# A decoder of four layers on one core: its long convolution as matmuls against diagonal matrices

**Profiler page.** How to read it: one execution, slowest core, us unless ns; L and a number is a source line. 1 busy time by engine, 2 the same in 40 slices (tenths; PEclk the granted TensorE clock), 3 DMA queues, 4 the chain that set the end, 5 groups by cost and what they waited for, 6 DMA issues and landing times. The chain is left out here.

```text
span 741.7 us, 13986 instructions
## 1 busy us (share of the span) xinstructions
PE 580.1 (78%) x5667; PEld 441.4 (60%) x5668; DVE 497.1 (67%) x1108; ACT 305.5 (41%) x550; POOL 167.6 (23%) x106
## 2 busy tenths in 40 slices
PE   4887896238998968657899979897987788888744
PEld 2355464226787845536778868675865466765522
DVE  4488677676668577755684473949456687639875
ACT  3455443114344426424323344453234343336446
POOL 3001102201223210040222232535125253400000
PEclk9999999567999979968999999999988899999955
DMA  8011000000131130100122213443003320000000
GB/s 341 35 35 53 2 3 1 1 0 22 44 106 44 43 114 2 44 1 1 43 85 87 85 43 86 115 112 87 1 1 86 78 67 2 2 2 2 2 0 30
DMA packets 17302, 35.40 MB, mean 48 GB/s; under 512 B 1747, under 2 KB 12118, under 8 KB 16982
## 3 DMA queue, kind: packets, MB, share of 16 engines
q1 hardware_dynamic: 17238, 34.50, 15.6%
HBM read 25.58 MB, written 0.52 MB: 35 GB/s over the span
## 5 line engine op out<-in xcount | busy, mean ns | idle before, releaser
L595 PE MATMUL score<-parts 128*128 128x512 f32 x576 | 160.4, 416 | 10.6 <-DVE pw L1251 4.5
L1251 DVE TENSOR_TENSOR pw<-score,pT 128x512 f32<-128x512 f32 x96 | 65.9, 688 | 89.7 <-ACT pT L1481 89.5
L595 PEld LDWEIGHTS score<-parts 128*128 128x128 f32 x576 | 105.0, 195 | 30.8 <-DVE parts L1235 4.7
L1481 ACT ACTIVATE pT<-score 128x512 f32<-128x512 f32 x96 | 57.2, 597 | 158.8 <-PE score L595 158.7
L595 PEld LDWEIGHTS ptb<-moe,pw 128*128 128x128 f32 x768 | 100.4, 195 | 8.7 <-issue 2.4
L595 PE MATMUL ptb<-moe,pw 128*128 128x128 f32 x768 | 102.0, 278 | 0.0
L1578 POOL TENSOR_TENSOR parts<-moe,parts 128x512 fp32r<-128x512 f32 (+1 forms) x32 | 59.3, 1854 | 159.0 <-ACT parts L1469 159.0
L1543 POOL TENSOR_TENSOR rstd<-ve,mhalf 128x4 f32<-128x4 f32 x28 | 29.0, 1037 | 276.1 <-DVE ve L1048 276.1
L1415 ACT ACTIVATE pw<-pw 128x1024 f32<-128x1024 f32 x40 | 42.3, 1057 | 73.9 <-DVE pw L984 73.8
L1409 ACT ACTIVATE pT<-ptb 128x512 f32<-128x512 f32 x80 | 43.6, 594 | 46.1 <-PE ptb L753 45.9
L601 PE MATMUL unit<-sA,y 128*128 128x128 f32 x96 | 20.1, 349 | 49.4 <-DVE y L1054 34.2
(11 more groups left out here) (211 smaller groups left out, 895.5 us busy)
## 6 DMA issues: line engine op xcount, KB each, us to landing
moe<-in_w SPq DMA_DIRECT2D x16, 768.0 KB, 4.4
vb<-km SPq DMA_DIRECT2D x64, 128.0 KB, 2.4
moe<-in_w SPq DMA_DIRECT2D x16, 384.0 KB, 3.3
moe<-in_w3qkv SPq DMA_DIRECT2D x1, 1536.0 KB, 6.5
sB<-in_packB SPq DMA_DIRECT2D x1, 1024.5 KB, 9.1
sA<-in_packA SPq DMA_DIRECT2D x1, 899.5 KB, 4.8
km<-in_wf SPq DMA_DIRECT2D x1, 768.0 KB, 4.1
x<-in_x SPq DMA_DIRECT2D x2, 256.0 KB, 4.1
```

The source lines that it names most:

```text
L595: return nc.tensor.matmul(o, l, r, start=first, stop=last, **kw)
L1251: v.tensor_tensor(pr[:, k % 4, :], score[k % 2][:, 512:1024], sg[:, k % 2, :], ALU.mult)\
L1481: a_.activation(sg[:, k % 2, :], score[k % 2][:, 0:512], ACT.Silu).then_inc(silued, 1)
```

**Old kernel.**

| | us |
|---|---|
| median of three runs | 745.52 |
| profiled execution, its own time | 743.53 |
| its span | 741.7 |
| TensorE busy | 580.1 (78%) |
| VectorE busy | 497.1 (67%) |
| ScalarE busy | 305.5 (41%) |
| GpSimd busy | 167.6 (23%) |
| convolution on VectorE, half 0 | 132.22 to 137.2 |
| convolution on VectorE, half 1, other steps between | 153.76 to 166.6 |
| transposes of its result, half 0 and half 1 | 1.11 and 1.11 |
| taps ready | 52.4 |
| first expert product | 171.39 |

**Task.**

```python
def _L1_attn_ref(x, delta, alpha, beta, gamma, omega):
    seq_len = x.shape[0]                       # 16
    p = jax.nn.sigmoid(delta)
    q = 1.0 - p * jax.nn.sigmoid(alpha)
    t = jnp.arange(seq_len, dtype=x.dtype)
    kernel = p * beta * jnp.exp(t[None, None, :] * jnp.log(q))
    k = jnp.einsum('dnl,dn->dl', kernel, gamma * scale)
    residual = x * omega
    # out[l, :, d] = sum over j <= l of k[d, j] * x[l - j, :, d], by FFT
    ...
    return jax.nn.silu(jnp.transpose(out, (2, 0, 1)) + residual)

x = x + _L0_ffn_ref(_layernorm(x), ...)
x = x + _L1_attn_ref(_layernorm(x), ...)       # the convolution
x = x + _L1_xattn_ref(_layernorm(x), ctx_1024, ctx_1024, ...)
x = x + _L1_ffn_ref(_layernorm(x), ...)        # 8 experts
```

**Patch.** The sum over taps is moved from VectorE to TensorE. GpSimd makes sixteen diagonal matrices from the taps (identity times tap, 2048 columns) once the taps are there. For each tile of 128 tokens TensorE adds up, in PSUM, the turned rows shifted by l steps as the stationary operand times diagonal matrix l; the result comes out with tokens on partitions, so there is no transpose of it. Tile t has 2t + 2 matmuls, of 128 or 64 output rows (tile 0 has 3): 21 in half 0, 52 in half 1. Each schedule step `conv` now has its own PSUM bank (two tiles for half 0, one for half 1), and ScalarE applies SiLU to each; VectorE then adds the result to x from SBUF. In half 1 the four `conv` steps stand in the schedule between the projections, the scores, the output product and the last norm of half 0.

```diff
@@ -103,7 +103,7 @@
 NF = {1: F1 // P, 2: F2 // P}
 
 
-AFTER = {1: ("o", A0), 2: ("o", X0), 3: ("f0",), 4: ("cv",), 5: ("o1", 1), 8: ("o2",), 9: ("o1", 2), 13: ("o", X3)}
+AFTER = {1: ("o", A0), 2: ("o", X0), 3: ("f0",), 5: ("o1", 1), 8: ("o2",), 9: ("o1", 2), 13: ("o", X3)}
 EPS = {7: 1e-6}
 FROM_Y = (7, 10)
 
@@ -399,6 +399,7 @@
 
         qf, p1, p1T, ycv = km[:, 4, :], km[:, 5, :], km[:, 6, :], km[:, 7, :]
         sg = pT
+        diag = vb[:, HB:HB + 4, :].rearrange("p b (l d) -> p (b l) d", d=D)
 
         qraw = [km[:, :, 512 * (G % 2):512 * (G % 2) + QN] for G in range(4)]
         kraw = [km[:, :, 512 * (G % 2) + QN:512 * (G % 2) + 2 * QN] for G in range(4)]
@@ -778,10 +779,25 @@
                     read(pe, "lo3")
                     read(pe, ("lnT", 2, c))
                     to_tokens(("f0", c), weff[:, :], yT, c)
-                elif kind == "cv":
-                    c, = args
-                    pe.wait_ge(convact, c + 1)
-                    turn_tiles(("cv", c), lambda i: oT[:, (HT * c + i) * P:(HT * c + i + 1) * P])
+                elif kind == "conv":
+                    c, part = args
+                    each, key = HT // (2 * (c + 1)), ("conv", c, part)
+                    u = new(key)
+                    if part == 0:
+                        pe.wait_ge(diag_set, 2)
+                        read(pe, ("lnT", 3, c))
+                    for i in range(each):
+                        t, o = HT * c + each * part + i, i * P
+                        if t == 0:
+                            mm(u[0:S, o:o + P], ycv[:, 0:S], diag[:, 0, :])
+                            mm(u[S:P, o:o + P], ycv[:, S:P], diag[:, 0, :], True, False)
+                            m = mm(u[S:P, o:o + P], ycv[:, 0:S], diag[:, 1, :], False, True)
+                            continue
+                        mm(u[:, o:o + P], ycv[:, t * P:(t + 1) * P], diag[:, 0, :], True, False)
+                        mm(u[S:P, o:o + P], ycv[:, 0:S], diag[:, 2 * t + 1, :], False, False)
+                        for l in range(1, 2 * t + 1):
+                            m = mm(u[:, o:o + P], ycv[:, t * P - l * S:(t + 1) * P - l * S], diag[:, l, :], False, l == 2 * t)
+                    m.then_inc(unit_full, 1)
                 elif kind == "qkv1":
                     n, c = args
                     pe.wait_ge(ld_b, 16)
@@ -1033,6 +1049,8 @@
                     elif L == 12:
                         for t in ts:
                             read(dve, ("o3", t))
+                    elif L == 4:
+                        dve.wait_ge(conv_added, c + 1)
                     elif L:
                         read(dve, AFTER[L] + (c,))
                     else:
@@ -1080,7 +1098,13 @@
                     c, = args
                     add_x(("f0", c), c, 2)
                 elif kind == "cv":
-                    add_x(("cv", args[0]), args[0])
+                    c, = args
+                    for part in range(2 * (c + 1)):
+                        read(dve, ("conv", c, part))
+                    dve.wait_ge(x_biased, nth("bias", 2, c) + 1)
+                    read(dve, ("f0", c))
+                    xs = x[:, HT * c:HT * (c + 1), :].rearrange("p t d -> p (t d)")
+                    v.tensor_tensor(xs, oT[:, half(c)], xs, ALU.add).then_inc(conv_added, 1)
                 elif kind == "o2":
                     add_x(("o2", args[0]), args[0])
                 elif kind == "lora":
@@ -1140,23 +1164,6 @@
                         link(v.tensor_reduce(kl[:, 0:16], spread(kg[:, 1, :, :], [[1, 16], [16, 16]]), AX.X, ALU.add))
 
                         v.tensor_tensor(kl[:, 0:1], kl[:, 0:1], Bc("omega"), ALU.add).then_inc(tapped, 1)
-                elif kind == "conv":
-
-                    c, part = args
-                    t0, t1 = c * HALF, (c + 1) * HALF
-                    taps = HB * (c + 1)
-                    if part == 0:
-                        dve.wait_ge(tapped, 1)
-                        read(dve, ("lnT", 3, c))
-                        link(v.tensor_scalar(oT[:, t0:t1], ycv[:, t0:t1], kl[:, 0:1], None, ALU.mult))
-                    for l in range(max(4 * part, 1), 4 * part + 4):
-                        o = max(t0, l * S)
-                        ins = v.scalar_tensor_tensor(oT[:, o:t1], ycv[:, o - l * S:t1 - l * S], kl[:, l:l + 1],
-                                                     oT[:, o:t1], ALU.mult, ALU.add)
-                        if l < taps - 1:
-                            link(ins)
-                        else:
-                            ins.then_inc(conv, 1)
                 elif kind == "qkv1":
                     n, c = args
                     key = ("v1", n, c)
@@ -1438,10 +1445,12 @@
                     else:
                         act.wait_ge(tap_arg, 1)
                         a_.activation(kg[:, 0, :, :], kg[:, 0, :, :], ACT.Exp).then_inc(tap_exp, 1)
-                elif kind == "conv" and args[1] == 2 * args[0] + 1:
-                    c = args[0]
-                    act.wait_ge(conv, c + 1)
-                    a_.activation(oT[:, half(c)], oT[:, half(c)], ACT.Silu).then_inc(convact, 1)
+                elif kind == "conv":
+                    c, part = args
+                    key, n = ("conv", c, part), HALF // (2 * (c + 1))
+                    full(act, key)
+                    o = HALF * c + n * part
+                    done(a_.activation(oT[:, o:o + n], bank(key)[:, 0:n], ACT.Silu), key)
                 elif kind == "qkv1":
                     n, c = args
                     for nm, dst in (("q", qf), ("k", kT)):
@@ -1560,6 +1569,11 @@
                         pool.wait_ge(row_rcp, g - nth("S", A3, 0) + 1)
                         p3 = pw[:, g % 3, :].rearrange("p (h k) -> p h k", k=S)
                         p_.tensor_tensor(p3, p3, spread(rc[:, g % 4, :], [[1, 16], [0, S]]), ALU.mult).then_inc(normed, 1)
+                elif kind == "taps" and args[0] == 2:
+                    pool.wait_ge(tapped, 1)
+                    for h in range(2):
+                        p_.tensor_tensor(diag[:, 8 * h:8 * h + 8, :], spread(A("ident"), [[0, 8], [1, D]]),
+                                         spread(kl[:, 8 * h:8 * h + 8], [[1, 8], [0, D]]), ALU.mult).then_inc(diag_set, 1)
                 elif kind == "o2":
 
                     c, = args
```

More of the change, by code:

```diff
@@ L483, in bass_decoder_kernel @@
         sig_exp, pq_done, log_q, tap_arg, tap_exp = (sem(n) for n in ("sig_exp", "pq_done", "log_q", "tap_arg", "tap_exp"))
-        conv = sem("conv")
-        convact = sem("convact")
+        diag_set = sem("diag_set")
+        conv_added = sem("conv_added")
         gate_arg, gate_exp = sem("gate_arg"), sem("gate_exp")
```

**After the run.** The edit cost 1.2% of the run time.

The kernel after takes 755.57 us (median of 10 runs, 751.52 to 757.88) beside 745.61 us for the kernel before (10 runs, 742.90 to 749.46): ratio 1.0115, 95% interval 1.0089 to 1.0141. So it is slower by 1.2%, about 8.6 us (6.6 to 10.5), where 0.3% faster was forecast. The two medians alone lie 9.96 us apart. The profiled execution has a span of 754.4 us (before 741.7).

The account below looks back on a forecast made before the run. The prediction took a chain of small steps, with TensorE mostly idle, to set the time between layer 0's last cross-attention pair and the first expert product. Terms -1 -0.5 -1.3 +0.8 gave -2 us: 743.5 us, range 738 to 749.

Parts of the forecast that it names:

- the products that make the diagonal matrices: GpSimd near 55 us, where it is idle: two products making the diagonals, forecast at twice 2.8 us.
- disturbed VectorE work: VectorE beside GpSimd's making of the diagonals near 55 us: at most 1 us disturbed.
- the one term to the slow side: The +0.8 us in the forecast sum of -1 -0.5 -1.3 +0.8 us.
- The convolution's stretch: Layer 0's last cross-attention pair to the first expert product, which was forecast at 170 to 172 us, about unchanged.
- the low-rank product: TensorE, behind half 0's convolution, until now at 138.84 us: starts up to 1 us sooner and runs fast.
- the chain of half 0: Half 0's convolution matmuls end near 138 us, which brings the chain forward by 1 to 2 us.
- work on TensorE from those turns: Half 1, from about 148 us: 4 us of projections, 15.1 us of convolution, 2.3 us of small products.
- the clock stay high in half 1: TensorE's queue is full in half 1, so its clock should stay high; 52 matmuls take 15.1 us.
- a warm start of the experts: First twelve expert matmuls, 4.63 us before: lose about 1.3 us because the clock should stay high.
- The strongest way to slower: Low clock through half 1: 52 matmuls take 25 us instead of 15.1, kernel 753 us; slower by over 1% had 0.13.

**Why the prediction was wrong.**

**The main cause: two GpSimd instructions that were counted as nearly free.** The prediction put the products that make the diagonal matrices at twice 2.8 us, near 55 us, "where GpSimd is idle", and allowed at most 1 us of disturbed VectorE work; in its sum the one term to the slow side is 0.8 us. That is the step that failed. It looked at whether the engine was idle, and not at what VectorE did at that moment. The products begin as soon as the taps are ready, and so does VectorE's next work in its queue, three copies of the keys from SBUF to SBUF. With the products beside them these took 4.56 us instead of 1.28. VectorE sets the pace there: the next reduction, and with it the reading of the scores, was put off by 3.3 us. With the two products added to the old kernel and nothing else changed, it took 751.5 us, 4.9 us (3.1 to 6.8) over before; with the full change and the products held back until the copies were done, 750.2 us for 755.6. Products held back in the old kernel showed no loss (745.9 us, ratio 0.9991, 0.9965 to 1.0017). So more than half of the loss, about 5 of 8.6 us, comes from this meeting, shown by adding it and by taking it away. The traces account for 3.3 us of it; the difference is inside the interval.

The product itself was mis-sized in the harmless direction, 2.07 us and not 2.8. The lengths look like waiting rather than sharing: the shortest, median and longest of the three copies are 488, 2112 and 2119 ns, so two of them took about one product each:

```profile
L1088 DVE TENSOR_SCALAR km<-y,hm x3: 488/2112/2119, 52.6 to 55.1; 128x512 f32<-128x512 f32 x3
```

The Trainium skill, SBUF — State Buffer, section "SBUF: two separate sides", says that VectorE and GpSimd have one port pair in common, and that a GpSimd instruction and a VectorE instruction of certain kinds (in a mode that uses two ports, or with two inputs from SBUF beside a GpSimd instruction that reads SBUF) hold it against each other: whichever starts first has it for its whole length. By that rule each copy would wait out a product, if the copies run in such a mode; the trace agrees with 2.11 us a copy beside 2.07 us a product. No run here shows the mode, and none varied the length of the products.

The old trace had the warning too. Four normalising steps of VectorE, 1.11 us elsewhere, took 2.13 us with a GpSimd product beside them:

```profile
130.17 2.13 DVE L1054 TENSOR_SCALAR y<-x,mv,rstd 128x128 f32<-128x128 f32 x4 [1.12 <-POOL rstd L1543]
130.18 1.26 POOL L1578 TENSOR_TENSOR parts<-moe,parts 128x512 fp32r<-128x512 f32 x1
```

**The clock did not add to it in a way that these runs show.** In the profiled run of the changed kernel TensorE, idle for 4.68 us behind the copies, was granted 0.51 of full speed from 59 to 63 us, its 1.2 GHz level, and from the reduction behind the copies to the last attention add 72.61 us went by for 70.08. It is tempting to lay these 2.5 us to the wait. But with the products alone the same 4.68 us of idling, and the same 1.98 us for the sixteen records of scores behind it, were followed by 70.08 us. And with the copies back at 1.28 us, the old kernel with the products held back took 70.99 us for this part, and the kernel with one matmul a tile 73.21 us. So the part varies by up to 3.1 us between traces, with and without the wait.

**The convolution's stretch was sized about right.** The prediction had 7.5 us of matmuls in half 0 and 15.1 in half 1; they took 8.0 and 13.4. It had the low-rank product up to 1 us sooner and the chain of half 0 1 to 2 us forward; counted from the last attention add the low-rank product came 0.7 us sooner, and the paired turns of the norms behind it 1.4 us sooner (22.31 us for 23.74). It had 21.4 us of work on TensorE from those turns to the turn that feeds the experts, and they took 21.9 us. It had the clock stay high in half 1: the projections ahead of its first convolution matmul still ran mostly at the low level (0.54 from 150 to 158.64 us), and from there to the turn ahead of the experts it was 1.00. It had 1.3 us from a warm start of the experts; the first twelve matmuls took 3.04 us for 4.63, but 4.48 us in the run with the products held back, so this gain is not in every run. The stretch as a whole shrank only from 47.06 to 46.41 us, because half 1 gave back more than half of what half 0 had gained: from the paired turns to the first expert product 24.84 us went by for 24.07. The exchange was even: about 15 us of VectorE's multiply-adds went, and the matmuls put in their place fill TensorE's queue. With one matmul a tile instead of 3 to 16, the other taps left out, the stretch fell to 34.21 us and the kernel to 736.2 us.

**The strongest way to slower was the wrong one.** It was named as a low clock through half 1, with 753 us. The time came near that, but by chance: the clock was high there.

**What stays open.** With the products out of the way, the change still costs 2.9 us (0.7 to 5.1), though its own stretch is up to 1 us shorter. In each of the three profiled runs with convolution matmuls the attention of layer 2, some 95 us later and unchanged, lasted 75.8 to 79.0 us, and in each of the three without 74.3 us; TensorE's granted clock in it was 0.76 to 0.80 instead of 0.82. That would be of the right size. But it is one profiled run of each kernel, the part behind it differs by up to 7.3 us between them as well (399.9 to 407.2 us), and no experiment moved this alone. The prediction had no term for such a loss, and its cause stays open.

**What to carry to other kernels.**

Before work is given to an idle GpSimd, look at what VectorE does in the same microseconds. Here its SBUF-to-SBUF copies were held up and VectorE was on the chain of waits, so that two products of 4.12 us together, which nobody needed for 80 us, put the chain off by 3.28 us. Hold such work back until VectorE reads PSUM; here one wait did it. And when a sum is moved from one engine's queue to another's on the same chain, count it in full on the new one: 15 us of multiply-adds against 21 us of matmuls changed the stretch by under 1 us. And before a difference between two traces is given to a cause, compare them by stages with a third: here unchanged stages differed by 1 to 5 us.

**What the runs showed of the hardware.**

- Two GpSimd products of 128x1024, 4.12 us together, lengthened three VectorE copies of 128x512 from 1.28 to 4.56 us. Beside a reduction and a subtraction of 128x1024 out of PSUM the pair took 3.75 us and those kept 1.22 and 1.23 us.
- The same 646 TensorE records of one attention stage took 48.2 us in three runs and 53.0 us in another, with mean granted clocks of 0.82 and 0.76, and the stage lasted 74.3 and 79.0 us. A difference of a few microseconds between two traces can be this alone.
